# Narrow queries first in VectorE's half, a second pair of banks for late odd score octets, and the last value projections moved to halves 49 to 52

### What is the reference?

```python
# layers 0 and 3 (narrow)
xn = rmsnorm(x, norm_w); q = xn @ wq; k = cond @ wk; v = cond @ wv
attn = softmax(einsum('btgrd,bsgd->bgrts', qg, k) / sqrt(8))
x = x + einsum('bgrts,bsgd->btgrd', attn, v).reshape(B, T, 128) @ wo
# layers 1 and 2 (wide)
q = x @ Wq; k = ctx @ Wk; v = ctx @ Wv            # 16 heads of 64
probs = softmax(einsum('bhqd,bhkd->bhqk', q, k) / 8 + col_bias)
x = einsum('bhqk,bhkd->bhqd', probs, v).reshape(B, T, 1024) @ Wo + bo + x
x = L3(L2(L1(L0(x))))
```

### Which lines change?

Three things change. `narrow_queries` of the next narrow job moves from behind `scores_out` and `outputs_out` to the front of VectorE's odd half, behind `add_input`. Scores of octets 55, 57, 59, 61 and 63 are written to the two fill banks, which by then have had their last fill, and the scores wait for the last octet that used the same banks and no longer for the octet before. The fills v7.0 to v7.3 move from halves 50, 53, 55 and 57 to halves 49, 50, 51 and 52; kn3.3 stays in 53.

```diff
--- before.py
+++ after.py
@@ -87,9 +87,10 @@
     30: ["v4.1", "v4.2"], 31: ["v4.3"], 32: ["k5.0", "k5.1"], 33: ["k5.2"], 34: ["k5.3", "v5.0"], 35: ["v5.1"],
     36: ["v5.2", "v5.3"], 37: ["k6.0"], 38: ["k6.1", "k6.2"], 39: ["k6.3", "v6.0"],
     41: ["v6.1"], 43: ["kn2.3", "v6.2"], 44: ["v6.3"], 45: ["k7.0"], 46: ["k7.1"], 47: ["k7.2"], 48: ["k7.3"],
-    50: ["v7.0"], 53: ["v7.1", "kn3.3"], 55: ["v7.2"], 57: ["v7.3"],
+    49: ["v7.0"], 50: ["v7.1"], 51: ["v7.2"], 52: ["v7.3"], 53: ["kn3.3"],
 }
 FILL_ORDER = [name for t in sorted(FILLS) for name in FILLS[t]]
+LAST_FILL = max(FILLS)
 KN_ORDER = [name for name in FILL_ORDER if name.startswith("kn")]
 
 
@@ -121,6 +122,16 @@
 def uses(n, h):
 
     return sum(2 if is_wide(m) else 1 for m in range(n)) + (h + 1 if is_wide(n) else 1)
+
+
+def scores_bank(o):
+
+    return "fill" if o >= LAST_FILL + 2 and o % 2 == 1 else "scores"
+
+
+def previous_scores(o):
+
+    return next((m for m in range(o - 1, -1, -1) if scores_bank(m) == scores_bank(o)), None)
 
 
 def narrow_index(n):
@@ -146,6 +157,7 @@
         pt_ps = [bank(f"pt_ps{i}") for i in range(2)]
         fill_ps = [bank(f"fill_ps{i}") for i in range(2)]
         v_ps, q_ps = bank("v_ps"), bank("q_ps")
+        banks = {"scores": scores_ps, "fill": fill_ps}
 
         y_ps, qn_ps, ms_ps = v_ps[:, 0:T], q_ps[:, 0:T], q_ps[:, T:T + 2]
 
@@ -590,7 +602,7 @@
                 for q in range(4):
                     cols = slice(q * S, (q + 1) * S)
                     last = nc.vector.tensor_tensor_reduce(
-                        out=probs[:, o % PROBS_RING, side, cols], in0=scores_ps[side][:, cols], in1=bias, scale=scale,
+                        out=probs[:, o % PROBS_RING, side, cols], in0=banks[scores_bank(o)][side][:, cols], in1=bias, scale=scale,
                         scalar=HUGE, op0=ALU.add, op1=ALU.min, accum_out=negmax[:, o % 2, side, q:q + 1])
                 last.then_inc(scores_read[side], 1)
 
@@ -625,6 +637,8 @@
                 o = 2 * n + h
                 if h == 1 and n >= 2:
                     add_input(n - 2)
+                if h == 1 and is_narrow(n + 1):
+                    narrow_queries(n + 1)
                 if valid(o):
                     scores_out(o, 0)
                 if valid(o - 1):
@@ -633,8 +647,6 @@
                     scores_out(o, 1)
                 if valid(o - 3) and (h == 0 or is_wide(n - 1)):
                     outputs_out((o - 3) // 2, (o - 3) % 2)
-                if h == 1 and is_narrow(n + 1):
-                    narrow_queries(n + 1)
                 if valid(o - 2):
                     transposes_out(o - 2, 0)
                     if not scalar_copy(o - 2):
@@ -769,9 +781,13 @@
             def scores(n, h):
                 o = 2 * n + h
                 l, b = job(n)
-                if o > 0:
-                    pe.wait_ge(scores_read[0], o)
-                    pe.wait_ge(scores_read[1], o)
+                out, m = banks[scores_bank(o)], previous_scores(o)
+                if m is None and o > 0:
+                    for i in range(2):
+                        pe.wait_ge(fill_read[i], len(FILL_ORDER[i::2]))
+                if m is not None:
+                    for side in range(2):
+                        pe.wait_ge(scores_read[side], m + 1)
                 if l in NARROW:
                     i = narrow_index(n)
                     pe.wait_ge(kd_made, 2 * i + 2)
@@ -782,7 +798,7 @@
                             ((qn_hi, keys_hi), (qn_lo, keys_hi), (qn_hi, keys_lo))):
                         for side in range(2):
                             rows = slice(32 * (2 * h + side), 32 * (2 * h + side) + 32)
-                            last = nc.tensor.matmul(scores_ps[side][:], queries_part[rows, n % 2, :],
+                            last = nc.tensor.matmul(out[side][:], queries_part[rows, n % 2, :],
                                                     keys_part[rows, :], start=(m == 0), stop=(m == 2))
                             if m == 2:
                                 last.then_inc(scores_full[side], 1)
@@ -795,7 +811,7 @@
                 for c in range(4):
                     for side in range(2):
                         rows = slice(side * WIDE_D, (side + 1) * WIDE_D)
-                        last = nc.tensor.matmul(scores_ps[side][:, c * S:(c + 1) * S], qT[rows, 4 * h + c, :],
+                        last = nc.tensor.matmul(out[side][:, c * S:(c + 1) * S], qT[rows, 4 * h + c, :],
                                                 kT[rows, f % KV_RING, 4 * h + c, b % 2 * S:(b % 2 + 1) * S],
                                                 start=True, stop=True)
                         if c == 3:
```

### What does the profiler show before the change?

One profiled execution on the slowest core, in us unless ns is written; L12 is line 12 of the kernel. 1 busy time (PEld: TensorE's weight loads), 2 busy tenths in 40 slices (PEclk: granted clock), 3 DMA queues, 4 the chain that ended last, 5 costly groups with the idle time before them and its releaser, 6 DMA issues.

```text
span 381.7 us, 10544 instructions
## 1 busy us (share of the span) xinstructions
PE 362.1 (95%) x3554; PEld 315.3 (83%) x3554; DVE 255.2 (67%) x1401; ACT 280.3 (73%) x1176; POOL 205.8 (54%) x236
## 2 busy tenths in 40 slices
PE   8899999999999999999999999999999999998675
PEld 7787789899998998888777778898999899877454
DVE  2999875547447466875766677566656766787882
ACT  4798998756567557656988988797658667666883
POOL 4897954723323327655776875243234335567852
PEclk9699999999999999999999999999999999999989
DMA  8924000000000000000000000000000000000000
GB/s 258 397 77 167 3 2 2 2 3 3 2 0 3 2 2 1 3 2 0 9 9 9 2 9 3 2 3 2 0 2 3 3 2 3 0 3 2 8 9 14
DMA packets 4739, 9.71 MB, mean 25 GB/s; under 512 B 592, under 2 KB 3152, under 8 KB 4432
## 3 DMA queue, kind: packets, MB, share of 16 engines
q1 hardware_dynamic: 4400, 8.72, 6.4%
q10 hardware_dynamic: 288, 0.33, 0.3%
HBM read 8.53 MB, written 0.52 MB: 24 GB/s over the span
## 4 chain that ended last, share of the span: by engine, by line
PE 80%; DVE 14%; ACT 3%; issue 1%; POOL 1%; DVEq 0%; POOLq 0%
PE pt_ps L811 12%; PE scores_ps L798 9%; DVE probs L592 9%; PE v_ps L861 9%; PE q_ps L765 7%; PE fill_ps L673 7%; PE fill_ps L674 7%; PE fill_ps L675 7%; PE v_ps L843 7%; PE scores_ps L785 6%; PE v_ps L832 4%; ACT probs L468 2%; PE v_ps L883 1%; DVE probsT L603 1%; DVE oT L610 1%
## 5 line engine op out<-in xcount | busy, mean ns | idle before, releaser
L468 ACT ACTIVATE probs<-probs,negmax 128x128 f32<-128x128 f32 x512 | 198.6, 391 | 81.5 <-DVE negmax L592 81.3
L361 POOL TENSOR_TENSOR probs<-probs,inv 128x512 f32<-128x512 f32 x128 | 136.5, 1069 | 161.8 <-DVE inv L599 161.4
L468 ACT ACTIVATION_READ_ACCUMULATOR probs<-probs,negmax 128x1 f32 x512 | 96.9, 189 | 0.0
L592 DVE CUSTOM_DVE_ANT_0 probs<-scores_ps,col_bias 128x128 f32<-128x128 f32 x256 | 58.1, 283 | 41.0 <-PE scores_ps L798 41.0
L592 DVE CUSTOM_DVE_ANT_0 probs<-scores_ps,no_bias,inv_rms 128x128 f32<-128x128 f32 x256 | 73.4, 342 | 12.5 <-PE scores_ps L785 12.0
L811 PE MATMUL pt_ps<-smalls,probs 128*128 128x128 f32 x512 | 70.8, 282 | 0.2 <-DVE probsT L603 0.2
L811 PEld LDWEIGHTS pt_ps<-smalls,probs 128*128 128x128 f32 x512 | 55.6, 142 | 14.4 <-issue 12.7
L603 DVE COPY probsT<-pt_ps 128x512 f32<-128x512 f32 x96 | 62.8, 682 | 2.7 <-PE pt_ps L811 0.6
L592 DVE DVE_READ_ACCUMULATOR2_ANT negmax<- 128x1 f32 x512 | 41.9, 82 | 0.0
L673 PE MATMUL fill_ps<-c_hi,w_hi 128*128 128x256 f32 x128 | 38.4, 300 | 0.2 <-DVE w_lo L556 0.2
L798 PE MATMUL scores_ps<-kT,qT 64*128 64x128 f32 x512 | 37.2, 285 | 0.0
(11 more groups left out here) (94 smaller groups left out, 592.5 us busy)
## 6 DMA issues: line engine op xcount, KB each, us to landing
kT<-in_kv_w SPq DMA_DIRECT2D x6, 512.0 KB, 5.2
w_qo<-in_qo_w SPq DMA_DIRECT2D x2, 1024.0 KB, 8.6
v<-in_ctxT SPq DMA_DIRECT2D x4, 256.0 KB, 9.6
v<-in_kv_w SPq DMA_DIRECT2D x2, 512.0 KB, 11.7
outT<-x SPq DMA_DIRECT2D x8, 64.0 KB, 1.6
x<-in_xT SPq DMA_DIRECT2D x1, 384.0 KB, 8.7
oT<-in_narrow_kv ACTq DMA_DIRECT2D x1, 320.0 KB, 3.0
wn<-in_narrow_w SPq DMA_DIRECT2D x2, 128.0 KB, 5.3
```

Of the source, the lines that this page charges most:

```text
L361: nc.gpsimd.tensor_tensor(p4, p4, inv[:, o % 2, side, :].unsqueeze(2).broadcast_to([P, 4, S]), ALU.mult,).then_inc(probs_made[side], 1)
L468: last = nc.scalar.activation(e, e, ACT.Exp, scale=-1.0, bias=negmax[:, o % 2, side, q:q + 1], accum_out=rowsum[:, o % 2, side, q:q + 1])
L592: last = nc.vector.tensor_tensor_reduce(out=probs[:, o % PROBS_RING, side, cols], in0=scores_ps[side][:, cols], in1=bias, scale=scale, sca ...
```

### What were the times without the change?

| | before |
|---|---|
| median time | 387.31 us (387.26 to 387.35, 2 runs) |
| the profiled execution's own time | 383.48 us |
| its span | 381.7 us |
| granted TensorE clock, mean | 0.987 |
| TensorE matmul busy | 362.1 us (95%) |
| ScalarE busy | 280.3 us (73%) |
| VectorE busy | 255.2 us (67%) |
| GpSimd busy | 205.8 us (54%) |
| chain that ended last | PE 80%, DVE 14%, ACT 3% |

### What was expected?

TensorE was taken to bound wide halves and fills, and a loop of scores, VectorE's readout and next queries the narrow halves. The sum was 387.31 - 2.6 - 2.1 + 2.8 = 385.4 us, range 383.0 to 388.0.

### What happened to the run time?

New time over old: 1.0084, so slower.

| | before | after |
|---|---|---|
| median time | 385.36 us (382.96 to 390.51, 22 runs) | 388.94 us (385.24 to 390.07, 23 runs) |
| ratio to before | | 1.0084 (95% interval 1.0055 to 1.0113) |
| span of the profiled execution | 381.7 us | 387.9 us |
| granted TensorE clock, mean of that execution | 0.987 | 0.962 |
| TensorE matmul busy | 362.1 us | 369.6 us |

The change makes the kernel 0.84% slower, about 3.2 us. The runs of before in this comparison were made together with those of after, so their median is not the 387.31 us known ahead.

What follows compares the result with a forecast made beforehand.

Steps and rivals of the forecast that it cites:

- The moved fills: Halves 49 to 52, which TensorE bounds: v7.2 and v7.3 moved there add 2.8 us; v7.0 and v7.1 cancel.
- the sum: Whole kernel: 387.31 us before, less 2.6 and 2.1 us, plus 2.8 us, giving 385.4 us.
- The tail's clock: End of the kernel, at a granted clock of 0.89: may move the time either way by about a microsecond.
- The middle narrow block: Middle narrow block: early queries remove 80% of TensorE's 3.3 us idle time before even scores, 2.6 us off.
- The last block: Last block, jobs 28 to 31: early queries and double score banks take 0.6, 0.8 and 0.7 us off, 2.1 together.
- strongest way to a slower kernel: Middle and last blocks: ScalarE's exponentials take up both gains while the fills cost their full price, ending at 390.1 us.

### Why was the prediction wrong?

The prediction was 385.4 us, a gain of 1.9 us; the change made the kernel 0.84% slower, about 3.2 us. **The main cause is TensorE's granted clock in the last 45 us.** From 340 us to the end it was 0.96 in the execution profiled before and 0.77 in the one after. A run without a trace lists only its mean over the whole execution. This mean was 0.979 before (37 runs, made beside the experiments) and 0.966 after (24 runs, 13 of them at 0.958 to 0.964). How much that costs is seen in the kernel before alone, whose own executions differ: with a mean clock of 0.986 or 0.987 they took 383.0 us (13 runs), with 0.967 they took 387.6 us (6 runs), which is 4.5 us for about 0.019 of mean clock. At that rate the drop of 0.0136 is worth, as an estimate, about 3.2 us, the size of the whole loss (about 2.5 us if seven runs of before that this mean leaves out, at 0.962 and 0.963, are counted, which makes it 0.977). At like clocks the two kernels are nearly level: at 0.965 to 0.969, 387.6 us before and 387.8 us after (6 and 7 runs); at 0.977 to 0.982, 386.1 us and 385.2 us (17 and 2 runs). So the schedule by itself neither lost nor brought much, and the forecast gain is missing there too.

The moved fills have a price of the same size, but the sum held it. With the four fills back in their old halves and the rest of the change made, the kernel took 385.8 us (1.0026 of before, 0.9983 to 1.0068) at a mean clock of 0.968: rid of the fills' price, at the low clock, it is level with before. The sum also started from 387.31 us, the median of two runs, where the 22 runs of the comparison have 385.36 us.

That a higher clock shortens the run, and is not merely what short runs have, was shown by adding work. Twelve 128x256 matmuls of no use in each of halves 55, 57, 59 and 61 of the changed kernel held the clock at 0.985 to 0.987 in all ten runs, and the time went from a median of 388.9 us to 385.9 us with 5.6 us more TensorE work (the ratios to before are 1.0084, 1.0055 to 1.0113, and 1.0028, 0.9989 to 1.0067, so 0.56% or about 2.2 us apart, with intervals that just overlap). The same work in halves 59 and 61 of the unchanged kernel made it 0.57% faster (0.9943 of before, 0.9905 to 0.9980). The trace shows the two speeds of one group: the 32 weighted-value matmuls of a narrow job take 1.08 us where the granted clock is 1.00 (2.4 GHz) and 1.94 us where it is 0.50 (1.2 GHz).

The Trainium skill, page "TensorE: Matmul & The Clock Gate", section "What's actually happening", says that the clock has these two levels and that activity releases the lower one; the two durations and the runs with added matmuls agree. Its section "HAM oscillation — how this bites in real kernels" describes the clock falling again where TensorE waits between bursts of work. The direction agrees here, with waits on other engines, of 2.1 us at most, instead of on DMA.

Point by point, by the steps of the prediction:

- **The tail's clock "may move either way by about a microsecond"** was the step that failed. The granted clock of 0.89 between 355 and 370 us stood in the trace before the change; it was allowed a microsecond either way and put at nothing in the sum. Between executions of the same kernel the clock is worth 4.5 us, and the change moved it one way: from 0.979 to 0.966 in the mean, about 3.2 us.
- **The moved fills: 2.8 us on**, because they go where TensorE sets the pace. Right. With the fills moved alone, the stretch from the middle block to octet 54's scores grew from 85.54 to 88.35 us, by 2.81 us, and the kernel took 389.5 us, 1.0121 of before (1.0044 to 1.0198).
- **The middle narrow block: 2.6 us off**, 80% of the idle time ahead of the even scores. Right in its mechanism, mis-sized. The stretch went from 87.96 to 86.55 us, so 1.4 us off. The five profiled kernels with the queries in the new place had 86.54 to 86.56 us, the three with the old place 87.76 to 87.96 us. The wait for the queries (3.3 us in five) vanished, and two shorter ones stood in its place: 1.1 us ahead of the even scores and 1.0 us for ScalarE's copy of the transposes.
- **The first narrow block** was left out of the sum. There VectorE had no idle time for the queries: they pushed the score readout of octet 1 back by 0.86 us, and ScalarE waited 1.76 us for it where it had waited 0.88 us. The stretch up to the first wide layer took 1.2 us longer with the whole change and 1.7 us longer with the queries moved alone. The clock at the start moves this stretch too. At the same granted clock from 10 to 30 us (0.83), four executions with the early queries took 141.6 to 142.1 us and two with the old place 140.5 and 140.9 us, so 0.7 to 1.7 us longer. At 0.74, one with the old place (the fills moved alone) took 143.1 us, and one with the early queries (added matmuls in halves 55 and 57) 142.4 us. So the price at like clocks rests on six executions, and it takes most of the middle block's gain.
- **The last block: 2.1 us off**, by the early queries and the second pair of banks. It did not show. From octet 54's scores to the end the traces show 57.5 us before and 60.9 us after, and 57.4 us with the added matmuls that keep the clock up. The scores were indeed no longer waited for: TensorE's 4.4 us of waiting for the queries behind 335 us went to nothing. The waits for the transposes' copies grew instead, from 3.5 us to 6.6 us on ScalarE's and from 0.6 us to 2.7 us on VectorE's. TensorE's waits sum to 9.9 us after and 10.3 us before, so it stood still about as long. The prediction had named the like of this as its strongest way to a slower kernel, with ScalarE's exponentials taking up both gains; it came in the last block and not in the middle one. TensorE's waits behind 335 us, before and then after:

```profile
PE scores_ps L785 <- DVE qn_lo L575: 4.4, 3, 2.1
PE v_ps L832 <- ACT probsT L485: 3.5, 2, 2.6
PE v_ps L843 <- DVE probsT L603: 0.6, 1, 0.6
...
PE v_ps L848 <- ACT probsT L497: 6.6, 4, 2.1
PE v_ps L859 <- DVE probsT L615: 2.7, 2, 1.7
```

  What this block takes at like clocks is not shown for the whole change. The trace nearest to it has the fills in their old halves and the rest of the change made (the banks for octets 59, 61 and 63 only); its clock from 340 us to the end was 0.95, against 0.96 before, and the block took 57.2 us against 57.5 us. An estimate gives more: if the two kernels are level at like clocks and the other stretches sum to +2.6 us (1.2 - 1.4 + 2.8), the block gives back about 2.6 us there.

What stays open: why these waits led to the lower clock more often than those of before. With the early queries alone the mean clock was 0.968, with no fill moved, and in their trace TensorE's waits behind 335 us sum to 9.1 us, against 10.3 us before. Moving the fills alone gave 0.973, but in four runs only. The runs show that more TensorE work in the last block holds the clock up (in two halves of the kernel before, in four of the changed one; in two of the changed one only from 0.966 to 0.972), not which pattern of waits lets it fall. What the second pair of score banks does by itself was not measured either: with the fills in their old place, the queries moved gave 1.0023 of before and queries and banks together 1.0026, both with intervals that hold 1.

### What carries over to other kernels?

Where TensorE waits for other engines in a late stage and the granted clock is below 1.00 in some of its slices, compare the clock of many executions before counting saved microseconds: here it moved the time by 4.5 us with no change to the code, more than any term of the sum. TensorE work moved from such a stage into one that TensorE bounds costs its full length there (2.81 us), and the stage that it left is emptier. An early call on an engine that works in program order delays the work that it passes, so the same move has to be costed in each stage: it gave 1.4 us in the middle block, where TensorE had waited for it, and took about as much (0.7 to 1.7 us) in the first, where a readout had to wait.

### What was not expected of the hardware?

Matmuls without any use made a kernel faster: 2.8 us more TensorE work in two waiting halves took the kernel before from 386.61 to 384.59 us. No single wait of TensorE in the last block was long (2.1 us at most after the change, by the waits), and still the granted clock fell to 0.57 from 348 to 352 us:

```profile
344.00:348.00 4.00, 2.41 (x24) 1.58 (x20) 4.00 (x22) 3.07 (x16) 2.86 (x6) 1.00 0.00 0
348.00:352.00 4.00, 3.90 (x28) 3.60 (x29) 3.52 (x20) 2.16 (x11) 4.00 (x5) 0.57 0.00 0
352.00:356.00 4.00, 4.00 (x34) 3.30 (x33) 1.69 (x9) 1.74 (x9) 1.36 (x2) 1.00 0.00 0
```

In this view of the kernel after, the low slice is the one in which TensorE is busy again, behind one in which it was busy for 2.41 of 4 us. There the price is paid by the work that comes after the wait, so a busy share of 3.90 of 4 us does not mean that TensorE is at its speed.
